# Two 256-column products per tile into one accumulator, in place of one 512-column product, with operations of the step body moved

## What was changed

Both halves of a table row are summed into the same 256 columns of the bank, by two products per tile with the same one-hot matrix; the second addition of z is gone. The constant OPEN goes from 3 to 4. Some operations stand at other places in the bodies of TensorE, ScalarE and VectorE.

```diff
-OPEN = 3
+OPEN = 4
...
                 for j in range(U):
-                    ins = pe.matmul(agg(bank), onehot[:, bass.ds(at + j * P, P)],
-                                    ring[:, bass.ds(row + j * 2 * D, 2 * D)], start=start and j == 0, stop=False)
-                    if j == 0 and not start:
-                        ins.then_inc(batch_used, 1)
+                    hot = pe.snap(at + j * P)
+                    for half in range(2):
+                        ins = pe.matmul(agg(bank)[:, 0:D], onehot[:, bass.ds(hot, P)],
+                                        ring[:, bass.ds(row + (2 * j + half) * D, D)],
+                                        start=start and j == 0 and half == 0, stop=False)
+                        if j == 0 and half == 0 and not start:
+                            ins.then_inc(batch_used, 1)
                 ins.then_inc(onehot_free, 1)
...
 (TensorE, body)
-                sum_part(4 * b + 3, 1, 4, True, False)
+                sum_part(4 * b + 3, 1, 2, True, False)
...
                     expert_in(0, s)
+                    turn_tile(1)
                 gnn2(1, mB, mB_free)
                 if tiles:
-                    turn_tile(1)
                     expert_out(0)
                     expert_in(1, s)
+                    turn_tile(2)
                 sum_part(4 * b + 4, 0, 1, True, False)
-                if tiles:
-                    turn_tile(2)
...
                     expert_in(4, s)
+                    turn_tile(5)
                 gnn1(0, mB, mB_free)
                 if tiles:
-                    turn_tile(5)
...
                 gnn2(0, mB, mB_free)
+                if tiles:
+                    turn_tile(6)
                 sum_part(4 * b + 6, 0, 1, True, False)
                 if tiles:
-                    turn_tile(6)
...
 (ScalarE, body)
+                copy_zT(mB, mB_free)
                 act.wait_ge(xw_free, 1)
                 act.sem_inc(xw_free, -1)
                 load_x(b + 1, s)
-                copy_zT(mB, mB_free)
...
-                y_is_free()
                 if tiles:
                     gelu(1, s)
                     load_tile(3, s)
+                y_is_free()
+                if tiles:
                     high_tile(2)
...
+                store_y(b)
+                if tiles:
                     gelu(4, s)
                     load_tile(6, s)
                     high_tile(5)
-                store_y(b)
                 relu_a(0, mB, mB_free)
-                if tiles:
-                    scale_out(4)
                 rows_are_sent(b)
                 apply(rows, y, scaled)
                 if tiles:
+                    scale_out(4)
                     gelu(5, s)
...
+                norm_x(b + 1, s, 1)
                 if tiles:
                     high_tile(6)
-                norm_x(b + 1, s, 1)
...
 (ScalarE: the wait for stage_free twice goes from prepare(2, 4) to the end of step 2)
 (VectorE)
                 dve.scalar_tensor_tensor(out=z[:, i, :], in0=hw[:, i, :], scalar=opeps[:, 0:1],
-                                         in1=agg(j % 2)[:, 0:D], op0=ALU.mult, op1=ALU.add).then_inc(chain, 1)
-                settle()
-                dve.tensor_tensor(z[:, i, :], z[:, i, :], agg(j % 2)[:, D:2 * D], ALU.add).then_inc(z_ready, 1)
+                                         in1=agg(j % 2)[:, 0:D], op0=ALU.mult, op1=ALU.add).then_inc(z_ready, 1)
...
-                onehots_part(1, 4, False)
+                onehots_part(1, 2, False)
...
-                deviations_2()
                 onehots_part(0, 1, False)
...
                 onehots_part(0, 4, False)
                 if tiles:
                     low_tile(2)
+                deviations_2()
...
                 onehots_part(1, 4, False)
+                add_z(0)
                 if prep:
                     prepare(b, 2)
                 moments(y)
-                add_z(0)
...
                 onehots_part(0, 2, True)
+                affine_rows()
                 onehots_part(0, 1, False)
-                affine_rows()
...
                 residual(0, mB, mB_free)
+                if picks:
+                    pick_tiles(NT, True, 1 - s)
                 if prep:
                     prepare(b, 4)
-                if picks:
-                    pick_tiles(NT, True, 1 - s)
...
-                onehots_part(1, 3, True)
+                onehots_part(1, 4, True)
```

More of the change, by code:

```diff
@@ L1198, in prepare @@
                     weight_hi(m - 1)
-                if m == NPIECES:
-                    act.wait_ge(stage_free, 2)
-                    act.sem_inc(stage_free, -2)
             def first_step():
@@ L1297, in body @@
                     scale_out(7)
+                if isinstance(b, int) and b == FFN_FROM - 1:
+                    act.wait_ge(stage_free, 2)
+                    act.sem_inc(stage_free, -2)
             def flush_lists():
```

## What the kernel has to compute

```python
x = x + _L0_gnn_ref(_layernorm(x), edge_index, ...)
x = x + _L0_ffn_ref(_layernorm(x)[None], ...)[0]
# _L0_gnn_ref:
agg = jax.ops.segment_sum(h[src], dst, num_segments=h.shape[0])
z = (1.0 + eps) * h + agg
z = relu(z @ W1 + b1) @ W2 + b2
r = z + h        # then relu(layernorm(r) * gamma + beta)
# _L0_ffn_ref: 2 of 8 experts per row, 256 -> 512 -> gelu -> 256
y = y + (gelu(xn @ W1[e] + b1[e]) @ W2[e] + b2[e]) * w_full[..., e, None]
```

## Baseline

| | before |
|---|---|
| median of 3 runs | 3201.24 us (3187.72 to 3207.98) |
| the profiled execution's own time | 3199.0 us |
| its span | 3197.3 us |
| mean granted TensorE clock | 0.823 |

### Its profile

How to read it: one execution, slowest core, us unless ns; L and a number is a source line. 1 busy time by engine, 2 the same in 40 slices (tenths; PEclk the granted TensorE clock), 3 DMA queues, 4 the chain that set the end, 5 groups by cost and what they waited for, 6 DMA issues and landing times. The chain is left out here.

```text
span 3197.3 us, 69256 instructions
## 1 busy us (share of the span) xinstructions
PE 1958.7 (61%) x12257; PEld 1228.8 (38%) x12258; DVE 1389.9 (43%) x4107; ACT 957.2 (30%) x2393; POOL 2187.7 (68%) x2013
## 2 busy tenths in 40 slices
PE   0055477777777776776767666565656345557736
PEld 0022255554545454454444343332323113235424
DVE  6755555555545554554535344333334223122231
ACT  4512244443433333332323232222212102123213
POOL 2475556677677777777777777777777777777622
PEclk9976699998989888898988777787777667689858
DMA  7554334444444444444444444444444434445422
GB/s 235 184 142 126 119 96 110 118 114 115 113 111 108 121 112 117 112 117 113 121 120 112 113 118 111 108 118 110 115 110 115 104 107 111 127 110 114 84 64 31
DMA packets 275750, 368.59 MB, mean 115 GB/s; under 512 B 99226, under 2 KB 215834, under 8 KB 275102
## 3 DMA queue, kind: packets, MB, share of 16 engines
q0 software_dynamic: 115824, 261.68, 32.8%
q10 hardware_dynamic: 71134, 66.90, 7.2%
q1 hardware_dynamic: 88144, 33.36, 4.0%
HBM read 273.96 MB, written 87.82 MB: 113 GB/s over the span
## 5 line engine op out<-in xcount | busy, mean ns | idle before, releaser
L623 POOL DMA_INDIRECT ring<-normed_rows,idx_now x1568 | 1570.0, 1001 | 524.5 <-issue 432.7
L790 PE MATMUL psum<-ring,onehot 128*128 x1968 | 632.2, 460 | 633.8 <-PEq L786 617.6
L790 PEld LDWEIGHTS psum<-ring,onehot 128*128 x1968 | 211.5, 108 | 972.6 <-issue 874.3
L639 POOL DMA_INDIRECT out<-ys,node x215 | 357.2, 1662 | 227.6 <-POOLq L638 148.0
L917 PE MATMUL psum<-xhi,w1hi 128*128 128x128 f16 x1720 | 394.7, 236 | 109.2 <-PEq L911 102.4
L1364 DVE TENSOR_TENSOR onehot<-iota_k,dst_f 128x512 f32 x492 | 340.7, 694 | 151.3 <-DVEq L1361 147.2
L917 PE MATMUL psum<-xlo,w1hi 128*128 128x128 f16 x1720 | 380.1, 227 | 0.0
L917 PE MATMUL psum<-xhi,w1lo 128*128 128x128 f16 x1720 | 379.6, 227 | 0.8
L1602 DVE TENSOR_TENSOR hid_lo<-g,hid_hi 128x512 f16<-128x512 f32 x215 | 148.8, 692 | 526.9 <-DVEq L1601 521.1
L1146 ACT ACTIVATE g<-psum,fb1s 128x128 f32<-128x128 f32 x860 | 244.5, 366 | 328.9 <-ACTq L1144 327.9
L934 PE MATMUL psum<-w2hi,hid_hi 128*128 x860 | 264.1, 307 | 103.1 <-PEq L930 101.5
(11 more groups left out here) (202 smaller groups left out, 2527.7 us busy)
## 6 DMA issues: line engine op xcount, KB each, us to landing
tile_in<-routed_rows ACTq DMA_DIRECT2D x215, 136.0 KB, 2.7
ring<-normed_rows,idx_now POOLq DMA_INDIRECT x1568
xin<-in_x SPq DMA_DIRECT2D x10, 1280.0 KB, 8.8
normed_rows<-pair SPq DMA_DIRECT2D x10, 1280.0 KB
xw<-in_x ACTq DMA_DIRECT2D x25, 512.0 KB, 4.1
out<-y ACTq DMA_DIRECT2D x25, 512.0 KB
ys<-in_ffn_W ACTq DMA_DIRECT2D x16, 512.0 KB, 4.0
idx_now<-in_src_cols SPq DMA_DIRECT2D x398, 2.0 KB
```

What stands on the lines that cost most here:

```text
L623: pool.indirect_dma_start(ring[:, (g * U + j) * 2 * D:(g * U + j + 1) * 2 * D], None, table, bass.IndirectOffsetOnAxis(ap=idx_now[:, g, j: ...
L639: pool.indirect_dma_start(out, bass.IndirectOffsetOnAxis(ap=node[:, q:q + 1], axis=0), ys[:, q, :], None, compute_op=ALU.add).then_inc(add ...
L790: ins = pe.matmul(agg(bank), onehot[:, bass.ds(at + j * P, P)], ring[:, bass.ds(row + j * 2 * D, 2 * D)], start=start and j == 0, stop=False)
```

## Measured

New time over old: 1.0131, so slower.

| | before | after |
|---|---|---|
| median | 3200.12 us (3187.72 to 3207.98, 4 runs) | 3238.47 us (3237.36 to 3241.17, 4 runs) |
| the profiled execution's own time | 3199.0 us | 3237.7 us |
| its span | 3197.3 us | 3236.0 us |
| mean granted TensorE clock | 0.823 | 0.810 |

The changed kernel is slower: ratio 1.0131, with a 95% interval of 1.0105 to 1.0157. Some 38 us were lost where some 11 us of gain were forecast.

A forecast was written before the change was run, and what follows sets the result against it. The prediction took GpSimd to bound the kernel from about 600 to 3000 us. It summed 3201 us, less 15 us for shorter waits, plus 3 us for TensorE's issue, to about 3189 us, between 3145 and 3230.

The forecast's parts named there:

- no change: Whole kernel: a time within 1% of the kernel before, given a chance of 0.67; the point forecast was 3189 us.
- GpSimd bounds the kernel from about 600 us on: From 600 to 3000 us GpSimd, not TensorE, sets the pace; some 389 of 400 us taken between 1800 and 2200 us.
- 36 us of slack: From 600 to 1000 us: what GpSimd's 285.3 us busy and 261 gaps of 0.3 us leave of 400 us.
- The extra issue is 0.1 to 0.3 us per batch: TensorE's edge sums: added time per batch from twice the weight loads and more register operations.
- the whole of TensorE's issue: Term of the sum for TensorE's extra issue over the whole kernel: 3 us added.
- expert products: TensorE's 256-column products, 0.42 us each with overlapping starts; from them eight products should take about as long as the four.
- A ring of eight batches hides it while GpSimd is the bound: Between gathers and TensorE's sums: eight batches in the ring hide 0.1 to 0.3 us of extra issue per batch.
- The strongest way to the other side: 0.5 us per batch starves the ring, 3240 us: Dense early steps, TensorE busy 304 of 400 us: extra loads and register operations starve the ring; slower by over 1%, chance 0.12.
- The moves and the shorter z take 10 to 20 us off: GpSimd's waits before 1400 us for places (90.0 us) and indices (45.7 us): shorter chains take 10 to 20 us off.
- VectorE's saved addition: VectorE, per window: one addition of 0.42 us less, with its settling about 50 us over 100 windows, nearly all off the path.

## Afterwards

### Why the forecast of "no change" failed

The forecast was 3189 us (3145 to 3230), 11 us faster; measured were 3238.47 us, 1.31% slower.

**The main cause of the measured outcome.** Two products per tile need seven address computations per batch of four tiles on TensorE's sequencer in place of three, and each holds up the stream of instructions. Batches that follow one another start 2.21 us apart in place of 1.71. In steps 3 to 9 GpSimd, which gathers, has to wait for the places of the routed rows, and these come behind TensorE's ordered work (VectorE, which writes the places, waited 168.8 us for TensorE's edge sums from 120 to 1400 us, against 138.7 before); there each step became 5.4 us longer, 33 of the 39 us of the span. With only the two products put into the old kernel it took 3254.62 us (ratio 1.0190); with only the moves it took 3180.47 us (0.9949). With two products of half the columns (half of the sum left out) the period stayed at 2.21 us, and with both products of a tile on one computed address (the remainder half left out) it fell to 1.70 us and the kernel took 3168.62 us (0.9912). Four register operations more per batch, added to the kernel with the moves alone and nothing else changed, took the period from 1.69 to 2.09 us and cost 1.5% (3224.64 us, 1.0096 against 0.9949). The lower clock is at most a small part: one product of 256 columns per tile, at a mean granted clock of 0.750 against the changed kernel's 0.810, took 3186.95 us (0.9978). That is 0.7% more than the run on one computed address, which had nearly the same period and a clock of 0.828; by this an estimate for the changed kernel's fall from 0.823 to 0.810 is some 4 of the 38 us.

**"GpSimd bounds the kernel from about 600 us on."** This is the step on which the rest stood, and it is half right. Between 1800 and 2200 us its 285 instructions are unchanged, and from the 401st gather (1009 us) to the last (3017 us) only 4.0 us were lost. It is wrong for 600 to 1000 us: there the forecast itself found 36 us of slack (285.3 us busy and 261 gaps of 0.3 us), and read it as room for a gain alone. It was the sign of another bound, the wait for the places, which could also grow. GpSimd's busy time there fell from 285.3 to 271.4 us.

**"The extra issue is 0.1 to 0.3 us per batch."** It measured 0.50 us, 1.7 times the upper end. In the sum the whole of TensorE's issue stood as 3 us; measured as the difference between the changed kernel and the moves alone it was some 58 us, with the gain from the shorter z already taken off. The size came from the columns and the overlap of expert products, whose 0.42 us rows say nothing of what stands between the products. The trace of before had the missing number: the line's three register operations of 74 ns per batch, and 1.71 us from batch to batch where four 512-column products took 1.03 us by their own row. At the full clock the array waited for the sequencer already, so no register operation added there could hide. The Trainium skill, "Advanced Engine Details and Errata", section "Sequencer Loop", says that a control instruction is executed by the sequencer in microcode, while engine instructions are pushed into a queue. The traces agree: four more loads and four more products left the period at 1.70 us, four more register operations took it to 2.09 us.

**"A ring of eight batches hides it while GpSimd is the bound."** After 1009 us this held: 4.0 us were lost in 1167 gathers. Before, in steps 3 to 9, it failed, since GpSimd was not the bound there. The ring was not starved: the wait for indices from 120 to 1400 us fell from 45.7 to 39.4 us. The loss came by another wait, for the places (90.0 to 114.0 us and one of 15.1 us more), on which the ring has no bearing, since GpSimd stands still in its own order until the places are there, and only then gathers on.

**"The strongest way to the other side: 0.5 us per batch starves the ring, 3240 us."** The price per batch and the time were right, to 2 us; the way there was not, so that the time met the measured one is in part luck. It was given 0.12, too little for a term whose size was guessed from rows of another operation.

**"The moves and the shorter z take 10 to 20 us off."** The direction held and the size nearly. The moves alone took 3180.47 us against 3192.06, some 12 us off, and the wait for the places fell to 78.8 us. With the shorter z as well, and two products per tile on one computed address, another 12 us or so went (3168.62 us, to 0.9912 from 0.9949), some 27 us in all. What of this is VectorE's saved addition was not taken apart.

### What to carry to other kernels

In a loop with computed addresses, count the register operations per pass on the engine's sequencer, and measure the distance from pass to pass where nothing waits; if it is longer than the array's work, each further address costs its full time (here 0.50 us for four), and wider products with fewer addresses are worth more than fewer columns. Slack of the engine that seems to bound a stretch is no reserve until it is known which wait makes it: here it was the wait for a result that comes behind TensorE's ordered work.

### What the runs showed of the hardware

- Plain register operations of TensorE's sequencer start 97 ns after one another (median of 1142 pairs before, 1014 after), though each lasts 36 ns by its row (median). From the start of an address computation to the next weight load of the edge sums it is 96 ns in the median of the changed kernel, where the computation lasts mostly 46 ns by its row, and 124 ns before, where it lasts 74 ns. Two weight loads of other lines with no register operation between them start 56 ns apart in the median (3794 pairs before).
- Eight weight loads and eight 256-column products took no longer per batch than four and four 512-column products (1.698 against 1.694 us) when the register operations were as many.
- The period hardly depended on the array's clock. In the trace of the changed kernel it was 2.20 us in the median of the 128 batches that ran wholly at the full clock and 2.23 us in the 52 wholly at the lower one. Between kernels it was 2.21 us at a mean granted clock of 0.810 with 256 columns per product and at 0.742 with 128; 1.707 us at 0.750 and 1.694 us at 0.825 with three address computations. The Trainium skill, "Advanced Engine Details and Errata", section "Clock Domains", has TensorE's sequencer at the same clock whether the array is idle or runs at its full clock. The nearly equal periods agree with that.
